# Counting GpSimd's lead over VectorE by column in the gather passes of a graph network

## The chip, the core and the metric

The kernel runs on one core of a Trainium2 chip. The metric is the device time of one execution in microseconds, the median of several runs. The profile is of one execution on the same kind of core, taken by the hardware profiler; its times are microseconds from the start of the span, and it shows each engine's instructions: TensorE (PE, with its weight loads as PEld), VectorE (DVE), ScalarE (ACT), GpSimd (POOL) and SyncE (SP).

## What is computed

The reference is a stack of four graph layers over 6250 nodes of 128 features and 106250 edges sorted by destination node: a graph convolution with batch norm, a filtered convolution over edge attributes, four edge convolutions with a maximum, and two graph convolutions. Each but the filtered one has at its heart the same step, which takes the rows of a node table by the edges' sources and reduces them by destination:

```python
msg = h[src] * norm[:, None]
out = jax.ops.segment_sum(msg, dst, num_segments=n_nodes)
...
agg = jax.ops.segment_max(msg, dst, num_segments=x.shape[0])
```

There are seven such steps: one for the first convolution, four with a maximum, two for the last convolutions.

## The kernel before

The edges are laid out as 128 partitions of T = 832 columns, so that a column holds 128 edges, one in each partition, and a partition's consecutive columns are consecutive edges. A pass (the function `passing`) goes through the 832 columns: for column t, the 128 source rows come in, and VectorE combines them with column t - 1 in one instruction (L1146), a running sum or maximum that starts anew where a new destination begins. Its count of finished columns is the semaphore `reduced`. The results stand in a ring of four blocks of 16 columns (`RUN`, in the tensor `WORK`) and are stored block by block by SyncE (L1210).

The rows of a column come in one of two ways. Of every 32 columns (a half; 64 columns are one round of the loop) GpSimd gathers the first 28, one indirect DMA of 128 rows for each column (L1033). The rows of the last four are made by TensorE, as products of the node table with one-hot matrices that VectorE builds: seven chunks for each half, one after every fourth gathered column (L1124), each followed by 21 matmuls (L1184). The one-hot matrices have two buffers, so VectorE waits where TensorE has not used the one before the last. Only in the first half of a pass are all 32 columns gathered; a pass has 732 gathers, and seven passes 5124.

At the start of a pass ScalarE and VectorE split the node table into three parts for these products (L1081 to L1087, L1107, L1113). VectorE begins with column 0 after that. GpSimd begins to gather as soon as ScalarE has written the first block's indices (`staged`), while the split is still going on.

Each engine runs its own instructions in the order in which they are written. What lets GpSimd go on is in `pool_part`: at the first column of each block c of 16 it waits for the block's indices, for the store of the block's earlier content, and for `reduced` to have come to (c - 1) x 16. `hold` is a wait that is left out when its value is a constant of zero or less; with a value in a register it counts itself too. The landing of column j is signalled by one of 32 semaphores, `landed[j % 32]`, and VectorE waits for it ahead of the column. After the pass GpSimd waits for all stores and then reads the run ends back, one gather for each 128 nodes (L872).

Of the kernel before, what the change touches and what calls it, by code (L numbers as in the profile page):

```python
# [31 lines left out]
HALF = 16  # L32
# [7 lines left out]
SPAN = BUFS * HALF  # L40
ROUNDS = T // SPAN
QUAD = 4
# [16 lines left out]
OWN = 28  # L59
BATCH = (COLS - OWN) * P  # L60
LAST = T // COLS - 1
CHUNKS = 7
PART = NT // CHUNKS
SPREAD = 32
# [4 lines left out]
assert T % SPAN == 0 and SPAN == 2 * SLOTS  # L69
assert SPAN == 2 * COLS and COLS == SLOTS and PART * CHUNKS == NT and QUAD * CHUNKS <= OWN < COLS  # L70
assert ONE + N_PAD < 0x7F00 and BATCH % SPREAD == 0
# [8 lines left out]
def gnn_kernel(nc, x, src, dst, edge_attr, edge_weight, w0, b0, gamma, beta, w_in2f, w_f1, b_f1,  # L80
# [7 lines left out]
    with ctx:  # L88
# [8 lines left out]
        def sem(name, phase=True):  # L97
            s = ctx.enter_context(nc.semaphore(name))
            if phase:
                cleared.append(s)  # L100
            return s

        def wait(eng, s, value):

            if not isinstance(value, int) or value > 0:
                eng.wait_ge(s, value)

        def hold(eng, s, value):


            if not isinstance(value, int) or value > 0:
                eng.wait_ge(s, value)
                if not isinstance(value, int):
                    eng.sem_inc(held[eng.engine], 1)
# [137 lines left out]
        def bank(i, n=1):  # L252
            return banks[i // 2][:, i % 2 * 512:(i % 2 + n) * 512]

        KW = PART * SPREAD // 2
        assert LOW * KW <= 512 and (CHUNKS - LOW) * KW <= 512

# [14 lines left out]
        staged, reduced = sem("staged"), sem("reduced")  # L272
# [293 lines left out]
        def table_row(ap, column):  # L566

            return bass.IndirectOffsetOnAxis(column.bitcast(u32), 0)
# [435 lines left out]
        def passing(maximum, times, pbase, fill=False, back=()):  # L1004
# [17 lines left out]
            def pool_part(pool):  # L1022
                def body(it, first=False):
                    for j in range(SPAN):
                        b, k = j // HALF, j % HALF
                        if k == 0:
                            c = it * BUFS + b
                            hold(pool, staged, c + 1)
                            hold(pool, stored[b], it * 16)
                            hold(pool, reduced, (c - 1) * HALF)  # L1030
                        if j % COLS >= OWN and not (first and j < COLS):
                            continue
                        pool.indirect_dma_start(RUN[:, b, k, :], None, table,  # L1033
                                                table_row(table, stage[:, b, k:k + 1]))\
                            .then_inc(landed[j % SLOTS], 16)
                body(0, first=True)
                pool.addr_align(256, max_nops=8)
                with pool.Fori(1, ROUNDS) as it:
                    body(it)
                for b in range(BUFS):  # L1040
                    pool.wait_ge(stored[b], stored_all[b])
# [14 lines left out]
            def act_part(act):  # L1056
# [4 lines left out]
                def rows_out(m, h):  # L1061
                    act.wait_ge(oh_used, m * CHUNKS)
                    wait(act, e_turned, m - 1)
                    act.copy(TOT[:, h, 0:BATCH], bank(2 + h)[:, 0:BATCH]).then_inc(e_copied, 1)  # L1064
# [30 lines left out]
            def dve_part(dve, st):  # L1095
# [4 lines left out]
                st.did(dve.tensor_copy(bank(6)[:, 0:LOW * KW], KEYS[:, 0:LOW * KW]))  # L1100
                st.did(dve.tensor_copy(bank(7)[:, 0:(CHUNKS - LOW) * KW], KEYS[:, LOW * KW:CHUNKS * KW]))
                st.join()
# [14 lines left out]
                def one_hot(it, h, c):  # L1117

                    n = (it * 2 + h) * CHUNKS + c
                    if c == 0:  # L1120
# [47 lines left out]
            def pe_part(pe):  # L1168
                def turn_rows(m, h):

                    pe.wait_ge(e_copied, m)
                    pe.wait_ge(reduced, (m - 1) * COLS + 1)
                    for q in range(COLS - OWN):
                        i = nc.tensor.transpose(bank(4 + h)[:, q * P:(q + 1) * P], TOT[:, h, q * P:(q + 1) * P],
                                                ident[:])
                    i.then_inc(e_turned, 1)

                def gather_rows(m, h, first=False):

                    for c in range(CHUNKS):  # L1180
                        pe.wait_ge(onehot, (m - 1) * CHUNKS + c + 1)
                        for k in range(PART):
                            for n in range(3):
                                i = nc.tensor.matmul(bank(2 + h)[:, 0:BATCH], PIECES[n][:, c * PART + k, :],  # L1184
                                                     OHOT[:, ((h + 1) * CHUNKS + c) % 2, k, :],
                                                     start=c + k + n == 0,
                                                     stop=c == CHUNKS - 1 and k == PART - 1 and n == 2)
                        i.then_inc(oh_used, 1)
                        if c == 0 and not first:
                            turn_rows(m - 1, 1 - h)  # L1190
# [5 lines left out]
                with pe.Fori(1, ROUNDS) as it:  # L1196
                    for h in range(2):
                        gather_rows(it * 2 + h, h)
                turn_rows(LAST, LAST % 2)
                pe.wait_ge(reduced, T)  # L1200
# [5 lines left out]
            def sp_part(sp):  # L1206
# [12 lines left out]
                def restore(g):  # L1219

                    if "table" in back:
                        sp.dma_start(TBL[:, gsl(g), :], group_rows(table, g)).then_inc(tbl_back[g], 16)
                    if "x" in back:
                        sp.dma_start(X[:, gsl(g), :], group_rows(x_rows, g)).then_inc(x_back[g], 16)
# [24 lines left out]
                if back:  # L1249
                    sp.wait_ge(oh_used, LAST * CHUNKS)  # L1250
                    restore(0)
# [546 lines left out]
```

## Time and profile before

| | us |
|---|---|
| median of 3 runs | 9029.35 (9028.45 to 9029.92) |
| the profiled execution | 9032.55 |
| its span | 9030.8 |
| busy: TensorE | 7422.5 (82%) |
| busy: GpSimd | 6706.2 (74%) |
| busy: VectorE | 5571.8 (62%) |
| busy: ScalarE | 822.7 (9%) |
| gathers of the passes, GpSimd busy | 4917.3, 5124 of them |

The busy shares are means over the whole span. The seven passes lie at about 147 to 1072, 2931 to 3859, 3946 to 4875, 4959 to 5888, 5971 to 6901, 6994 to 7925 and 8013 to 8942 us; between the first two lies the filtered convolution, which works differently. A row of the list of waits gives the time that an engine sat idle, and what ended it; "issue" stands for nothing that the profile shows. A busy piece of a GpSimd gather is the writing of its descriptors; the rows land later.

### The profile page before, as it was taken

How to read it: one execution, taken by the hardware profiler on the slowest of the kernel's cores; microseconds unless marked ns; L12 is line 12 of the kernel's file. 1: busy time of each engine (PE TensorE's matmuls, PEld its weight loads, DVE VectorE, ACT ScalarE, POOL GpSimd, SP SyncE). 2: the span in 40 equal slices, each digit the busy share in tenths (PEclk: the TensorE clock that was granted, in tenths of full speed). 3: DMA queues.
4: the chain of work that ended last, by engine and by line, in shares of the span. 5: the costliest groups of instructions: out<-in, count | busy, mean ns of one | idle time of the engine just before them, and what ended most of it. 6: DMA issues, size and time to landing. Idle time of an engine off the chain costs nothing. (4 is left out here: it accounts for less than half of the span.)

```text
span 9030.8 us, 122361 instructions
## 1 busy us (share of the span) xinstructions
PE 7422.5 (82%) x35457; PEld 4040.5 (45%) x35457; DVE 5571.8 (62%) x11977; ACT 822.7 (9%) x2270; POOL 6706.2 (74%) x6440
## 2 busy tenths in 40 slices
PE   5999658888886899959996899869995899959994
PEld 2444347777775444434443444434443344434442
DVE  6666534444444766656665766656665766666665
ACT  3000021111114000010001000010001000010000
POOL 5777768888883777767777777777776777777776
PEclk8999867777777999979998999979997999979997
DMA  6555635555554333333333333333334333343334
GB/s 237 178 172 176 189 82 77 77 76 77 76 79 102 112 115 113 115 110 116 116 115 115 111 116 111 115 116 115 112 116 141 112 114 113 115 124 116 116 112 145
DMA packets 626104, 1071.11 MB, mean 119 GB/s; under 512 B 150295, under 2 KB 464641, under 8 KB 571275
## 3 DMA queue, kind: packets, MB, share of 16 engines
q0 software_dynamic: 298336, 418.15, 22.2%
q1 hardware_dynamic: 324568, 649.52, 20.8%
q14 instruction: 222, 1.81, 0.1%
q10 hardware_dynamic: 2940, 1.00, 0.1%
q8 instruction: 38, 0.62, 0.0%
HBM read 514.13 MB, written 562.57 MB: 119 GB/s over the span
## 5 line engine op out<-in xcount | busy, mean ns | idle before, releaser
L1033 POOL DMA_INDIRECT WORK<-table,stage x5124 | 4917.3, 960 | 1784.1 <-issue 1540.7
L1184 PE MATMUL bank<-TF,XF 128*128 128x512 bf16 x17150 | 5176.3, 384 | 564.1 <-DVE TF L1124 561.4
L1184 PE MATMUL bank<-TF,Z 128*128 128x512 bf16 x8575 | 3287.6, 383 | 0.0
L1184 PEld LDWEIGHTS bank<-TF,XF 128*128 128x128 bf16 x17150 | 1670.1, 99 | 2664.7 <-DVE TF L1124 497.5
L1124 DVE TENSOR_TENSOR TF<-AF,bank 128x3584 bf16<-128x3584 bf16 x1225 | 2466.8, 2014 | 124.6 <-PE bank L1184 124.3
L1146 DVE SCALAR_TENSOR_TENSOR WORK<-WORK,RESET 128x128 f32<-128x128 f32 x2928 | 1030.9, 352 | 1055.8 <-DMA WORK<-table,stage 825.5
L1352 POOL DMA_INDIRECT acc<-TOT,stage x832 | 1296.0, 1558 | 274.4 <-issue 200.0
L1184 PEld LDWEIGHTS bank<-TF,Z 128*128 128x128 bf16 x8575 | 847.4, 99 | 1037.5 <-issue 45.1
L1146 DVE SCALAR_TENSOR_TENSOR WORK<-WORK,KEEP 128x128 f32<-128x128 f32 x2196 | 772.2, 352 | 793.4 <-DMA WORK<-table,stage 609.7
L1557 DVE SCALAR_TENSOR_TENSOR BASE<-bank,WEIGHT,BASE 128x128 f32<-128x128 f32 x832 | 234.1, 344 | 744.7 <-PE bank L1427 744.7
L1064 ACT COPY TOT<-bank 128x512 f32<-128x512 f32 x175 | 102.4, 585 | 6024.3 <-PE bank L1184 6024.3
L1437 PE MATMUL bank<-BASE 128*128 128x128 f32 x1664 | 321.6, 355 | 281.1 <-ACT TOT L1486 235.5
L1437 PEld LDWEIGHTS bank<-BASE 128*128 128x128 f32 x1664 | 286.5, 259 | 305.1 <-DVE BASE L1537 174.2
L1426 PE MATMUL bank<-WF2G,FT 128*128 128x128 f32 x1664 | 415.6, 341 | 0.0
L1427 PE MATMUL bank<-W21Q,ATT 81*128 81x128 f32 x1664 | 409.5, 337 | 0.0
L1531 DVE SCALAR_TENSOR_TENSOR BASE<-BASE,KEEP,WORK 128x128 f32<-128x128 f32 x832 | 287.7, 346 | 108.5 <-issue 64.5
L1426 PEld LDWEIGHTS bank<-WF2G,FT 128*128 128x128 f32 x1664 | 346.8, 257 | 0.0
L1427 PEld LDWEIGHTS bank<-W21Q,ATT 81*128 81x128 f32 x1664 | 341.3, 253 | 0.0
L1415 PE MATMUL bank<-ATT,W1Q 81*128 81x128 f32 x1664 | 333.4, 362 | 0.0
L1415 PEld LDWEIGHTS bank<-ATT,W1Q 81*128 81x128 f32 x1664 | 283.2, 257 | 66.7 <-issue 65.0
L605 PE MATMUL bank<-ident,FE 128*128 128x128 f32 x392 | 80.8, 358 | 271.8 <-ACT FE L598 149.2
L1537 DVE SCALAR_TENSOR_TENSOR BASE<-bank,SRCF,lower 128x128 f32<-128x128 f32 x832 | 284.9, 342 | 15.9 <-issue 15.8
(256 smaller groups left out, 3301.3 us busy)
## 6 DMA issues: line engine op xcount, KB each, us to landing
run_rows<-WORK SPq DMA_DIRECT2D x357, 1024.0 KB, 4.5
WORK<-table,stage POOLq DMA_INDIRECT x5124, 2.5
fill_rows<-BASE SPq DMA_DIRECT2D x52, 1024.0 KB, 4.2
WORK<-fill_rows SPq DMA_DIRECT2D x104, 512.0 KB
AF<-src_keys SPq DMA_DIRECT2D x175, 128.0 KB, 5.3
table<-TF SPq DMA_DIRECT2D x56, 384.0 KB
WORK<-carry_rows SPq DMA_DIRECT2D x49, 384.0 KB, 7.3
acc<-TOT,stage POOLq DMA_INDIRECT x832, 3.3
```

What stands on the lines that cost most here:

```text
L1033: pool.indirect_dma_start(RUN[:, b, k, :], None, table, table_row(table, stage[:, b, k:k + 1]))\
L1124: dve.tensor_tensor(OHOT[:, (h * CHUNKS + c) % 2, :, :].rearrange("p k (a e) -> p k a e", e=SPREAD), EKEYS[:, 1 - h, :].rearrange("p (a e) ...
L1146: dve.scalar_tensor_tensor(RUN[:, b, k, :], RUN[:, bp, kp, :], scale[:, ds(t, 1)], row, op0, op1).then_inc(reduced, 1)
L1184: i = nc.tensor.matmul(bank(2 + h)[:, 0:BATCH], PIECES[n][:, c * PART + k, :], OHOT[:, ((h + 1) * CHUNKS + c) % 2, k, :], start=c + k + n ...
L1352: pool.indirect_dma_start(acc_dram[a], bass.IndirectOffsetOnAxis(stage[:, h, j % HALF:j % HALF + 1].bitcast(u32), 0), TOT[:, j // QUAD % 2 ...
L1415: m = nc.tensor.matmul(bank(2 + q % 2)[:, j * P:(j + 1) * P], W1Q[:, j, :], ATT[:, q % 4, :], start=True, stop=True)
L1426: nc.tensor.matmul(o, GH[:, q % 2, j * P:(j + 1) * P], WF2G[:], start=True, stop=False)
L1427: m = nc.tensor.matmul(o, ATT[:, q % 4, :], W21Q[:, j, :], start=False, stop=True)
L1437: m = nc.tensor.matmul(bank(1)[:, j * F:(j + 1) * F], SAME[:, q % 4, j, :], MSG[:, q % 2, j, :], start=True, stop=True)
L1531: dve.scalar_tensor_tensor(HX[:, s, :], HX[:, s - 1 if s else 2 * QUAD - 1, :], KEEP[:, ds(t, 1)], FILL[:, h, k, :], ALU.mult, ALU.add)\
L1537: dve.scalar_tensor_tensor(SAME[:, q % 4, j, :], bank(6 + q % 2)[:, j * P:(j + 1) * P], SRCF[:, ds(t, 1)], lower[:], ALU.is_equal, ALU.mul ...
L1557: dve.scalar_tensor_tensor(MSG[:, q % 2, j, :], bank(4 + q % 2)[:, j * F:(j + 1) * F], WEIGHT[:, ds(n * QUAD + j, 1)], HX[:, q % 2 * QUAD ...
```

## The change

The hold on `reduced` is taken out of what happens at each block's first column. In its place, at every fourth column t, GpSimd waits for `reduced` to have come to t - 8. The new hold stands ahead of the test that skips the last four columns of a half, so it is there at column 28 of a half too, where no gather follows. The holds on the indices and on the stores stay where they are.

```diff
+LEAD = 8
...
                             c = it * BUFS + b
                             hold(pool, staged, c + 1)
                             hold(pool, stored[b], it * 16)
-                            hold(pool, reduced, (c - 1) * HALF)
+                        if j % QUAD == 0:
+                            hold(pool, reduced, it * SPAN + j - LEAD)
                         if j % COLS >= OWN and not (first and j < COLS):
                             continue
                         pool.indirect_dma_start(RUN[:, b, k, :], None, table,
```

Here QUAD is 4, SPAN 64, HALF 16, COLS 32 and OWN 28. Two places show it, both in GpSimd's stream. `WORK<-table,stage` is one column's gather, what stands in brackets is waited for, and xN is N alike in a row. First the start of a pass, before:

```order
L1033 DMA WORK<-table,stage 128x128 [waits staged]
L1033 DMA WORK<-table,stage 128x128 x15
L1033 DMA WORK<-table,stage 128x128 [waits staged]
L1033 DMA WORK<-table,stage 128x128 x15
L1033 DMA WORK<-table,stage 128x128 [waits reduced,staged]
```

The same place in the changed kernel:

```order
L1035 DMA WORK<-table,stage 128x128 [waits staged]
L1035 DMA WORK<-table,stage 128x128 x11
L1035 DMA WORK<-table,stage 128x128 [waits reduced]
L1035 DMA WORK<-table,stage 128x128 x3
L1035 DMA WORK<-table,stage 128x128 [waits reduced,staged]
```

The first wait for VectorE has moved from the 33rd gather to the 13th. Second the loop, the second block of a round (columns 16 to 31, of which 12 are gathered), before:

```order
L112 REGISTER_ALU
L112 REGISTER_ALU [waits staged,stored1]
L1033 DMA WORK<-table,stage 128x128 [waits reduced]
L1033 DMA WORK<-table,stage 128x128 x11
L112 REGISTER_ALU
```

The same block in the changed kernel:

```order
L113 REGISTER_ALU
L113 REGISTER_ALU [waits staged,stored1]
L1035 DMA WORK<-table,stage 128x128 [waits reduced]
L1035 DMA WORK<-table,stage 128x128 x3
L113 REGISTER_ALU
L1035 DMA WORK<-table,stage 128x128 [waits reduced]
L1035 DMA WORK<-table,stage 128x128 x3
L113 REGISTER_ALU
L1035 DMA WORK<-table,stage 128x128 [waits reduced]
L1035 DMA WORK<-table,stage 128x128 x3
L113 REGISTER_ALU
L113 REGISTER_ALU [waits reduced]
```

One wait for `reduced` ahead of twelve gathers has become one ahead of each four, and the last row is the wait at column 28, with no gather behind it in this half.

## Rows read from the trace of the kernel before

**Rows 1.** The page's costliest groups: busy us, mean ns | idle before, releaser.

```profile
L1033 POOL DMA_INDIRECT WORK<-table,stage x5124 | 4917.3, 960 | 1784.1 <-issue 1540.7
...
L1124 DVE TENSOR_TENSOR TF<-AF,bank 128x3584 bf16<-128x3584 bf16 x1225 | 2466.8, 2014 | 124.6 <-PE bank L1184 124.3
```

**Rows 2.** GpSimd's waits, whole span: us in total, times, longest us.

```profile
POOL WORK L1033 <- issue: 1540.7, 4968, 14.9
...
POOL WORK L1033 <- DVE WORK L1146: 44.5, 146, 0.3
```

**Rows 3.** Timeline of GpSimd, second pass: start us, us, what, [idle before <-releaser].

```profile
2930.97 1.02 POOL L1033 DMA_INDIRECT WORK<-table,stage  x1 [120.96 <-ACT stage L1059]
...
3855.32 0.95 POOL L1033 DMA_INDIRECT WORK<-table,stage  x1 [0.31 <-issue]
3862.60 0.95 POOL L872 DMA_INDIRECT NR<-run_rows,idx_max  x1 [6.33 <-DMA run_rows<-WORK]
```

**Rows 4.** VectorE's waits in the second pass, 2945 to 3860 us.

```profile
DVE WORK L1146 <- DMA WORK<-table,stage: 205.6, 177, 4.5
```

**Rows 5.** Timeline of GpSimd, the 13th gather of each of the seven passes.

```profile
161.67 0.94 POOL L1033 DMA_INDIRECT WORK<-table,stage  x1 [0.30 <-issue]
...
2946.13 0.95 POOL L1033 DMA_INDIRECT WORK<-table,stage  x1 [0.30 <-issue]
...
3960.95 0.95 POOL L1033 DMA_INDIRECT WORK<-table,stage  x1 [0.30 <-issue]
...
4974.48 0.95 POOL L1033 DMA_INDIRECT WORK<-table,stage  x1 [0.30 <-issue]
...
5986.41 0.95 POOL L1033 DMA_INDIRECT WORK<-table,stage  x1 [0.30 <-issue]
...
7009.56 0.95 POOL L1033 DMA_INDIRECT WORK<-table,stage  x1 [0.30 <-issue]
...
8028.47 0.95 POOL L1033 DMA_INDIRECT WORK<-table,stage  x1 [0.30 <-issue]
```

**Rows 6.** Timeline of VectorE, the first four columns of each pass.

```profile
167.72 1.72 DVE L1146 SCALAR_TENSOR_TENSOR WORK<-WORK,KEEP 128x128 f32<-128x128 f32 x4
...
2950.73 1.72 DVE L1146 SCALAR_TENSOR_TENSOR WORK<-WORK,RESET 128x128 f32<-128x128 f32 x4
...
3965.01 1.74 DVE L1146 SCALAR_TENSOR_TENSOR WORK<-WORK,RESET 128x128 f32<-128x128 f32 x4
...
4978.86 1.70 DVE L1146 SCALAR_TENSOR_TENSOR WORK<-WORK,RESET 128x128 f32<-128x128 f32 x4
...
5991.19 1.71 DVE L1146 SCALAR_TENSOR_TENSOR WORK<-WORK,RESET 128x128 f32<-128x128 f32 x4
...
7014.34 1.71 DVE L1146 SCALAR_TENSOR_TENSOR WORK<-WORK,KEEP 128x128 f32<-128x128 f32 x4
...
8033.23 1.70 DVE L1146 SCALAR_TENSOR_TENSOR WORK<-WORK,KEEP 128x128 f32<-128x128 f32 x4
```

**Rows 7.** Timeline after the first pass: GpSimd's run ends waiting for VectorE.

```profile
1101.43 0.96 DVE L1286 SCALAR_TENSOR_TENSOR XF<-NR,XF 128x768 f32<-128x768 f32 x1
...
1102.66 0.94 POOL L872 DMA_INDIRECT NR<-run_rows,idx_sum  x1 [2.41 <-DVE XF L1286]
```

**Rows 8.** Timeline of VectorE, second pass, columns 4 to 7 and 12 to 15.

```profile
2954.29 1.71 DVE L1146 SCALAR_TENSOR_TENSOR WORK<-WORK,RESET 128x128 f32<-128x128 f32 x4
...
2963.92 1.71 DVE L1146 SCALAR_TENSOR_TENSOR WORK<-WORK,RESET 128x128 f32<-128x128 f32 x4
```

**Rows 9.** The gathers' line, whole span: duration in ns, and landing after issue.

```profile
L1033 POOL DMA_INDIRECT WORK<-table,stage x5124: 942/952/1093, 146.7 to 8938.0; - x198
...
DMA to landing us min/median/max: 2.4/2.5/6.2
```

**Rows 10.** Timeline, fourth pass: columns 532 to 535 on VectorE, column 544's gather.

```profile
5564.07 1.80 DVE L1146 SCALAR_TENSOR_TENSOR WORK<-WORK,RESET 128x128 f32<-128x128 f32 x4
...
5567.00 0.95 POOL L1033 DMA_INDIRECT WORK<-table,stage  x1 [0.30 <-issue]
```

## The prediction

> **What bounds the kernel now.** The page comes first. TensorE is its busiest engine, which invites the reading that matmuls set the time, but the table of costly groups says more about GpSimd: 5124 gathers (seven gather passes of 732) of 0.960 us each [rows 1]. The list of GpSimd's waits is read next. Of the idle time ahead of gathers, nearly all is "issue", in 4968 pieces, which is the fixed pause between one gather and the next; only 146 pauses of 0.3 us are put down to VectorE, and those are no longer than the fixed one [rows 2]. So the hold on `reduced`, the count of columns that VectorE has done, never stops GpSimd in the kernel before. The timeline of the second pass shows what that means: its first gather starts at 2930.97 and its last at 3855.32, 731 steps in 924.35 us, 1.2645 us a step, which is a gather and its 0.30 us pause with nothing else in between [rows 3]. Everything after the pass (stores, GpSimd's own reads of run ends at 3862.60) follows the last gather [rows 3]. VectorE on the other hand waits 205.6 us in this pass for gathers to land [rows 4]. The chain inside a pass is therefore GpSimd's gathers, from the first to the last, without a gap. VectorE and TensorE follow it. An idle microsecond of GpSimd between first and last gather is a microsecond of the kernel, and this decides how the change is to be costed.
>
> **The change, part by part.** It removes the hold at the start of each block of 16 columns, which let GpSimd go on once VectorE was 16 columns behind the block's start (so up to 32 columns ahead at the block's end). It adds a hold at every fourth column t, for `reduced` at t - 8. No gather, transfer or instruction of another engine is added, removed or put into another order; only GpSimd's stream has new waits.
>
> *The start of a pass.* GpSimd begins to gather while VectorE still splits the table into its three parts, so the first columns are always gathered far ahead. Before, 32 columns are free of the hold. Now 12 are: at t = 12 the hold wants `reduced` at 4, the first four columns done. In the second pass GpSimd comes to that gather, its 13th, at 2946.13 [rows 5], and VectorE does its first four columns from 2950.73 for 1.72 us, to 2952.45 [rows 6]. GpSimd has to stand for 6.32 us. The same difference, end of the first four columns less start of the 13th gather, in the seven passes in order: 7.77, 6.32, 5.80, 6.08, 6.49, 6.49 and 6.46 us [rows 5, 6], together 45.4 us. To this comes the time from VectorE's signal to GpSimd's next start. No such wait stands in a pass now; the nearest row is a read of run ends that waited for VectorE: VectorE's instruction ended at 1101.43 + 0.96 = 1102.39 and GpSimd began at 1102.66, 0.27 us [rows 7]. Seven times that is 1.9 us. Sum: 45.4 + 1.9 = 47.3 us. Behind the waiting instruction stand the other 719 gathers of the pass, and behind those the run ends. VectorE needs the held gather only for its 13th column, which it starts at 2963.92 [rows 8]; released at 2952.72, and landed the usual 2.5 us after issue [rows 9], it is there at 2955.2. So the late gather delays nobody at that moment. It costs because GpSimd's remaining work begins 6.6 us later.
>
> *The next holds of the same pass* I cost at nothing, because the first wait has put GpSimd back. At t = 16 GpSimd now arrives at 2952.72 + 4 x 1.2645 = 2957.78 and wants the eighth column, done at 2954.29 + 1.71 = 2956.00 [rows 8]. At t = 24 it arrives at 2967.89 and wants the sixteenth, done at 2963.92 + 1.71 = 2965.63 [rows 8]. Without the first wait both would have stopped it, by less than the first one does; the waits do not add up, the largest counts.
>
> *The rest of the pass.* GpSimd is slower than its followers, so the lead that it starts with is used up and VectorE ends up waiting for landings. There the hold is narrowest at the first column of a half of 32, since GpSimd skips the last four columns of the half before. The closest case I found late in a pass: the first gather of a half starts at 5567.00, and the four columns that its new hold wants end at 5564.07 + 1.80 = 5565.87, 1.13 us earlier [rows 10]. Against a reaction of 0.27 us that leaves 0.86 us, so the hold costs nothing here. If that cover went, each of some 25 halves in seven passes would pay what is missing.
>
> *The extra instructions.* Each round of 64 columns has 12 more holds, 12 x 12 rounds and 11 in the first round, 155 a pass and 1085 in all, each a wait, a count and mostly a register step. Now there are three holds ahead of the first gather of every block, and the list of waits has no idle piece for them beyond the fixed pause [rows 2]. I take zero; the upper bound is that each shows 0.05 us, a sixth of that pause, 54 us.
>
> *A rule that speaks against moving gathers.* The longest of the 5124 gathers took 1.093 us against a median of 0.952 [rows 9], although VectorE's one-hot instruction of 2.014 us ran 1225 times beside them [rows 1]. The Trainium skill, SBUF — State Buffer, section Who interferes with whom, says that descriptors of a GpSimd DMA cannot be written while VectorE runs a two-port performance mode, and come only when that instruction ends. By that rule a gather moved from the split of the table to beside a one-hot could wait 2 us more, five gathers a pass, 70 us in all. The row is against it; it is counted among the rivals.
>
> Sum against the profiled execution: span 9030.8, time 9032.55; 9032.55 + 47.3 = 9079.9. The median of the runs shown is 9029.35, 3.2 us below the profiled execution, so the forecast for the median is 9029.35 + 47.3 = 9076.7, or 0.5% slower.
>
> **Rivals.** *The hold stops GpSimd in every half (slower still).* If the release has to come two gathers ahead (2.5 us) to keep the pace, because an emptied queue is slow to refill, the first gather of a half is late: 2.5 - 1.13 = 1.4 us at the narrowest, and I allow 0.5 us as a mean since most halves have more room. 0.5 x 25 x 7 = 88 us on top: 9165. It decides from the point where the needed head start exceeds 1.13 us. Against it: the 0.27 us reaction. The cost of 1085 holds (up to 54 us, 9131) belongs to the same case, as both show as a slower step than 1.2645. So does a third: a gather that starts beside a one-hot instruction waits for its end, 5 x 2 us x 7 = 70 us, 9147, against which stands the longest gather of 1.093 us [rows 9].
>
> *GpSimd makes the wait good (no change).* The mean gather is 0.960 and the median 0.952 [rows 1, 9]; the excess, 0.008 x 5124 = 41 us, comes from a minority of slow gathers. If these are slow because gathers run far ahead and collide with something, the shorter lead takes the excess away and 47 - 41 = 6 us are left: 9036. For it: slow gathers exist at all. Against it: most of a pass already runs with the lead used up, as VectorE's 205.6 us of waiting shows [rows 4], so the change alters little there.
>
> *GpSimd becomes quicker than that (faster).* If all gathers fell to the shortest of the trace, 0.942 [rows 9], 0.018 x 5124 = 92 us would go: 9029 + 47 - 92 = 8984. Nothing but that one row speaks for it.
>
> *The hold does not bind.* It would need VectorE to have four columns done within the 15.2 us that twelve gathers take; it does so after 21.5 us in the second pass [rows 3, 5, 6]. Time 9029. The order of VectorE's work ahead of its first column is not touched, so I give it almost nothing.
>
> **How the numbers follow.** Forecast 0.82; slower still 0.10 (of it 0.01 for the gathers held by one-hots); no change 0.05 (with the hold that does not bind); faster 0.03. A difference under 0.2%, 18 us, is about what a measurement of this kernel cannot tell from none. So slower 0.92, same 0.05, faster 0.03. The forecast's own spread: reaction between zero and twice 0.27 us, so 45 to 49 us, and a change of the step by up to 0.0025 us either way over 5124 gathers, 13 us: 9062 to 9092. Upward the range takes in the lower half of the slower rival's prices, to 9106; downward no more than the spread.
>
> **What would show it.** In the changed profile, GpSimd's waits should hold seven pieces put down to VectorE of 6 to 8 us, some 47 us together, each ahead of a 13th gather, and nothing longer than the fixed pause later in a pass. The step from the 13th to the last gather should stay at 1.2645 us, and a pass should last 931 us instead of 924. VectorE should begin to wait for landings earlier in a pass, and TensorE to starve earlier with it. If GpSimd shows more than seven long waits, or pauses over 0.31 us at every fourth gather, the slower rival holds; if the step shrinks, the other two.

## The result, and the profile after

The changed kernel takes 9076.57 us (median of 8 runs, 9071.2 to 9081.68) against 9028.9 us before (8 runs, 9023.53 to 9034.69): a ratio of 1.0053, 95% interval 1.0043 to 1.0064. That is 47.7 us slower; 47.3 had been forecast.

The page of the profile after looks almost the same (these are the lines that answer to [rows 1], and the line of VectorE's one-hots):

```profile
span 9084.9 us, 124307 instructions
...
L1035 POOL DMA_INDIRECT WORK<-table,stage x5124 | 4916.1, 959 | 1837.3 <-issue 1483.3
...
L1126 DVE TENSOR_TENSOR TF<-AF,bank 128x3584 bf16<-128x3584 bf16 x1225 | 2466.3, 2013 | 81.8 <-PE bank L1186 81.8
```

The gathers themselves are as long as before. What has grown is the idle time ahead of them, 1837.3 against 1784.1 us. GpSimd's waits, as in [rows 2], say whom it is waited for (us in total, times, longest):

```profile
POOL WORK L1035 <- issue: 1483.3, 4764, 16.3
...
POOL WORK L1035 <- DVE WORK L1148: 152.4, 342, 8.3
```

VectorE now ends 342 pauses. Most of these are the fixed pause of 0.305 us that stands ahead of every gather, before as after, and adds nothing to the difference: 342 x 0.305 = 104.3, and 152.4 - 104.3 leaves 48.1 us of real waiting. Almost all of it is in seven rows of GpSimd's timeline, the 13th gather of each pass, the same gathers as in [rows 5]:

```profile
170.65 0.94 POOL L1035 DMA_INDIRECT WORK<-table,stage  x1 [8.34 <-DVE WORK L1148]
...
2963.66 0.95 POOL L1035 DMA_INDIRECT WORK<-table,stage  x1 [6.89 <-DVE WORK L1148]
...
3986.80 0.95 POOL L1035 DMA_INDIRECT WORK<-table,stage  x1 [6.00 <-DVE WORK L1148]
...
5008.13 0.95 POOL L1035 DMA_INDIRECT WORK<-table,stage  x1 [6.23 <-DVE WORK L1148]
...
6027.40 0.95 POOL L1035 DMA_INDIRECT WORK<-table,stage  x1 [7.06 <-DVE WORK L1148]
...
7056.93 0.95 POOL L1035 DMA_INDIRECT WORK<-table,stage  x1 [7.06 <-DVE WORK L1148]
...
8081.14 0.95 POOL L1035 DMA_INDIRECT WORK<-table,stage  x1 [7.04 <-DVE WORK L1148]
```

The number in brackets is the idle time ahead of the gather. Together they are 48.6 us, less 2.1 for seven fixed pauses: 46.5. VectorE's timeline of the second pass shows what released it:

```profile
2961.68 1.71 DVE L1148 SCALAR_TENSOR_TENSOR WORK<-WORK,RESET 128x128 f32<-128x128 f32 x4
...
2974.81 1.71 DVE L1148 SCALAR_TENSOR_TENSOR WORK<-WORK,RESET 128x128 f32<-128x128 f32 x4
```

The first four columns end at 2963.39, and GpSimd starts 0.27 us later, at 2963.66. The 13th column is done from 2974.81, 11.2 us after its gather was issued, so that gather came in time. VectorE's waits in the pass, as in [rows 4], show where the loss comes out instead:

```profile
DVE WORK L1148 <- DMA WORK<-table,stage: 218.4, 182, 4.7
```

Between 2945 and 3880 us it waits 12.8 us more for landings than before (218.4 against 205.6). Its waits for TensorE to use a one-hot matrix fall at the same time from 19.2 to 13.8 us, so 7.4 us of waiting are left on balance, which is what the pass has grown by. As the prediction said, the waits begin earlier: the first column that waits for its landing is number 36 of the pass (counted from 0), against 82 before, and TensorE's second wait for a one-hot comes 78 us after the pass's first gather, against 143. The last gather of the pass and the next thing that GpSimd does:

```profile
3873.65 0.95 POOL L1035 DMA_INDIRECT WORK<-table,stage  x1 [0.30 <-issue]
3880.93 0.95 POOL L873 DMA_INDIRECT NR<-run_rows,idx_max  x1 [6.33 <-DMA run_rows<-WORK]
```

The last gather starts 931.7 us after the first (2941.91), against 924.35 before [rows 3], and the run ends follow at the same distance, after 6.33 us of waiting in both. First to last, the seven passes are 49.4 us longer. The profiled execution as a whole is 54.1 us longer (9086.65 against 9032.55); the other 4.7 us lie outside these seven rows of gathers, and were not followed further.

### The profile page after: what moved, and what is told of

Read it like the earlier page. It is cut to its first block and busy times, and to the rows that moved or that the text cites. A ratio compares the mean times of both kernels' runs of the same rounds, so it can differ in the third digit from the quotient of the medians.

```text
span 9084.9 us, 124307 instructions
## 1 busy us (share of the span) xinstructions
PE 7432.6 (82%) x35457; PEld 4034.0 (44%) x35457; DVE 5568.8 (61%) x11977; ACT 823.3 (9%) x2270; POOL 6708.3 (74%) x6440
## 5 line engine op out<-in xcount | busy, mean ns | idle before, releaser
L1035 POOL DMA_INDIRECT WORK<-table,stage x5124 | 4916.1, 959 | 1837.3 <-issue 1483.3
```

The lines of the kernel that those rows point to most:

```text
L1035: pool.indirect_dma_start(RUN[:, b, k, :], None, table, table_row(table, stage[:, b, k:k + 1]))\
```

## Experiments

Two theories were set against each other. S: the loss is the one wait at the start of each pass. H: it is the hold within the loop, because it binds there or by its 1085 added instances. The first four kernels ran beside a kernel before at 9028.06 us, the last four, in another series, beside one at 9043.97; each is compared with its own.

### New holds in the loop only

```diff
-                        if j % QUAD == 0:
+                        if first and k == 0:
+                            hold(pool, reduced, (c - 1) * HALF)
+                        if not first and j % QUAD == 0:
                             hold(pool, reduced, it * SPAN + j - LEAD)
```

> The first round of each pass keeps the old holds (32 columns free); the loop has the new hold at every fourth column, t - 8. Theory S (the cost is GpSimd's one wait ahead of the 13th gather of each pass): back to the kernel before, 9029 us, plus up to 4 us where the first round of the loop meets a VectorE that is still within 8 columns (in the trace of before the column 56 that the hold at column 64 wants ended up to 0.44 us after that gather's start). Theory H (the holds of the loop cost, by binding in each half or by their 1008 extra instructions): near the changed kernel, 9070 to 9077.

Measured: 9033.07 us, ratio 1.0007 (0.9998 to 1.0016). The loss of 47 us is gone with the old start, although the loop holds GpSimd at every fourth column. Of the 5.0 us that are left, 3.5 show where they were expected, at the first gather of the loop (column 64) in four of seven passes; in the second pass:

```profile
3007.56 0.95 POOL L1037 DMA_INDIRECT WORK<-table,stage  x1 [1.46 <-DVE WORK L1150]
```

Another 2.3 us are pauses at gathers that have no hold, described at the end. H falls for the steady part of a pass: at no other hold does the trace show a wait for VectorE beyond the fixed pause. In the changed kernel the first wait covers the place at column 64.

### Old holds and one wait at the 13th gather

```diff
                             hold(pool, reduced, (c - 1) * HALF)
+                        if first and j == 12:
+                            hold(pool, reduced, 4)
```

> The kernel before, with one wait added: ahead of the 13th gather of each pass, for VectorE's first four columns. All other holds are the old ones. Theory S: the changed kernel's time, 9029 + 47 = 9076 us, and seven waits of 6 to 8.3 us in GpSimd's list. Theory H: 9029.

Measured: 9071.74 us, ratio 1.0050 (1.0036 to 1.0064), against 1.0053 of the whole change. GpSimd's list of waits:

```profile
POOL WORK L1035 <- DVE WORK L1148: 90.0, 143, 8.3
```

90.0 - 143 x 0.305 = 46.4 us beyond the fixed pauses. One instruction a pass does what the change does.

### The same wait, for twelve columns

```diff
+                        if first and j == 12:
+                            hold(pool, reduced, 12)
```

> As e2, but the one wait is for VectorE's first twelve columns, which end 7.1 us after the first four in every pass (2959.56 against 2952.45 in the second). Theory S: the time moves one for one with that wait, 7 x 7.1 = 50 us more than e2, 9126. If instead the work behind GpSimd could take up a late start, less than that: 9080 to 9100. Theory H: 9029.

Measured: 9123.66 us, ratio 1.0105 (1.0089 to 1.0120), 95.6 us over the kernel before. The list of waits:

```profile
POOL WORK L1035 <- DVE WORK L1148: 134.5, 125, 15.5
```

134.5 - 125 x 0.305 = 96.4 us of waiting. Within the interval of the measurement, some 13 to 14 us either way, the kernel's time follows GpSimd's idle time one for one: 46.4 us cost 43.7 with the wait for four columns, 96.4 cost 95.6 here. No part of the late start is seen to be taken up behind it.

### The same number of holds with a lead of 28

```diff
-LEAD = 8
+LEAD = 28
```

> The changed kernel with LEAD = 28: the same hold at every fourth column, all its instructions in place, but so far ahead of VectorE that it never has to stop GpSimd. Theory S: 9029 us. If the 1085 added holds cost by being there: up to 54 us more, 9040 to 9083. Theory H by binding holds: 9029 as well.

Measured: 9029.41 us, ratio 1.0000 (0.9991 to 1.0009). The longest wait for VectorE is the fixed pause:

```profile
POOL WORK L1035 <- DVE WORK L1148: 125.9, 413, 0.3
```

At this lead 150 holds a pass are added, 144 in the loop and 6 in the first round, 1050 in all. They are hidden where, as here, the wanted column is done long before: by the interval each costs at most 8 ns (0.0009 x 9028 / 1050).

### A lead of 12

```diff
-LEAD = 8
+LEAD = 12
```

> The changed kernel with LEAD = 12: the first wait is then ahead of the 17th gather. GpSimd comes there four steps (5.06 us) later than to the 13th, so of the 45.4 us 45.4 - 7 x 5.06 = 10.0 are left, and 1.9 of reaction: theory S gives 12 us, 9028 + 12 = 9040. If a lead of 12 columns cost anything later in a pass: more than 9045.

Measured: 9056.67 us, ratio 1.0016 (1.0007 to 1.0025), 12.7 us over its kernel before. The wait has moved to the 17th gather. Its hold follows one on the indices, and in three of the seven passes the profile puts the wait down to "issue". The second pass is one of them, GpSimd's timeline and then VectorE's:

```profile
2952.24 0.95 POOL L1035 DMA_INDIRECT WORK<-table,stage  x1 [0.30 <-issue]
2955.89 0.95 POOL L1035 DMA_INDIRECT WORK<-table,stage  x1 [2.70 <-issue]
```

```profile
2953.09 1.72 DVE L1148 SCALAR_TENSOR_TENSOR WORK<-WORK,RESET 128x128 f32<-128x128 f32 x4
```

The seven waits come to 15.9 us beyond the fixed pauses, 4.0 more than the 11.9 worked out (10.0 and 1.9 of reaction), as GpSimd begins 0.75 to 1.07 us after VectorE's four columns here, not 0.27.

### A lead of 16

```diff
-LEAD = 8
+LEAD = 16
```

> The changed kernel with LEAD = 16: the first wait is ahead of the 21st gather, 10.1 us after the 13th, when VectorE has its four columns: no wait, 9028. If it is the lead within the loop that costs: about halfway between LEAD = 28 and LEAD = 8, 9040 to 9060.

Measured: 9042.39 us, ratio 1.0001 (0.9992 to 1.0011). GpSimd's list of waits:

```profile
POOL WORK L1035 <- DVE WORK L1148: 114.0, 374, 0.3
```

No wait, no loss that the runs can tell, and no halfway point between the leads of 28 and 8: the loss ends where the wait at the start ends.

### A lead of 4

```diff
-LEAD = 8
+LEAD = 4
```

> The changed kernel with LEAD = 4. Two terms. At the start the wait moves to the 9th gather, 5.06 us longer: 45.4 + 35.4 + 1.9 = 83 us. In every half the hold now wants the group of four columns just gathered, where the room was 1.1 to 2 us with LEAD = 8: by the trace of before the last column of that group ends some 1.9 us after the half's next gather would start, 2.2 with the reaction: 2.2 x 25 x 7 = 385 us, and the other groups of a half 0.2 us each, 144 x 7 x 0.2 = 200. Together 9028 + 83 + 385 to 585, so 9500 to 9700, and GpSimd's list of waits full of VectorE. If the hold binds at the start alone: 9111.

Measured: 9632.84 us, ratio 1.0655 (1.0639 to 1.0672), 588.9 us. Now the hold does bind in every half. One such place, GpSimd's timeline and then VectorE's:

```profile
3136.68 0.95 POOL L1035 DMA_INDIRECT WORK<-table,stage  x1 [0.30 <-issue]
3140.33 0.95 POOL L1035 DMA_INDIRECT WORK<-table,stage  x1 [2.69 <-DVE WORK L1148]
```

```profile
3139.19 0.35 DVE L1148 SCALAR_TENSOR_TENSOR WORK<-WORK,RESET 128x128 f32<-128x128 f32 x1 [0.60 <-DMA WORK<-table,stage]
```

The half's last gathered column has to land and be done (3139.54) before GpSimd may start the next half's first gather, and it starts 0.79 us after that. Of the terms, the start was right (81.9 us beyond fixed pauses, 83 worked out). The halves' first gathers wait 480.7 us in 168 places, 2.86 each, where 2.2 had been expected; the longer reaction, 0.5 us, makes up most of the difference. The other groups wait about 26 us and not 200, which fits a stop at the start of the half that puts GpSimd back for the rest of it, as the first wait of a pass does. With 13.4 us of pauses at gathers that have no hold (described at the end) that is 602 us of waiting, against 588.9 us measured.

### One gather fewer in each half

```diff
-            return T // COLS if k < OWN else 1
+            return T // COLS if k < OWN - 1 else 2 if k < OWN else 1
...
-                        if j % COLS >= OWN and not (first and j < COLS):
+                        if (j % COLS >= OWN and not (first and j < COLS)) or (j % COLS == OWN - 1 and not first):
                             continue
...
-                        else:
+                        elif slot < OWN - 1 or first:
                             dve.wait_ge(landed[slot], base[slot] + it * 32 + 16 * (h + 1))
```

> The kernel before, with the gather of the 28th column of every half left out from the second round of each pass on (VectorE takes what stands in that column's place): 2 x 12 x 7 = 168 gathers fewer, nothing else. If GpSimd's unbroken row of gathers is what a pass lasts: 168 x 1.2645 = 212 us less, 8816. If TensorE or VectorE holds the pass: no change, or a small part of it. At 27 gathers a half takes GpSimd 34.1 us, still above seven chunks of 21 matmuls at 4.53 us and 0.45 for the transposes, 32.2.

Measured: 8843.21 us, ratio 0.9777 (0.9762 to 0.9792), 200.8 us less. The gathers' line, durations in ns (min/median/max), against [rows 9]:

```profile
L1033 POOL DMA_INDIRECT WORK<-table,stage x4956: 942/955/1095, 147.0 to 8749.9; - x199
```

168 gathers fewer give back 1.20 us each, 95% of a step of 1.2645. The remaining ones are a little longer, 962.2 ns in the mean (4768.5 us over 4956) against 959.7 [rows 1]; 2.5 ns x 4956 is 12 us, about what is missing. GpSimd's row of gathers is what a pass lasts, while TensorE is the busiest engine of the page.

## Why the prediction was right, and where a step of it was not

- **The number.** The difference of the medians came out at 47.7 us where 47.3 had been forecast, which is closer than the measurement can tell: its interval is 39 to 58 us. In the profiled execution the start of a pass was 0.8 us below its term, the rest of it 2.9 above, and 4.7 us outside the gathers stood in no term. That the total fell so near is in part luck.
- **The bound.** That GpSimd gathers without a gap, and that its idle time is the kernel's, is shown three times: by the wait for four columns, by the wait for twelve, and by the gathers left out.
- **The start of a pass.** The seven waits were worked out at 47.3 us; they were 46.5. The reaction, taken from a read of run ends, was 0.27 us in all seven. What differs are the third and fourth pass, 0.4 us shorter each, where VectorE began a little sooner.
- **The next holds at nothing.** In the second pass the gathers after the 13th follow at the fixed pause, that of column 16 with its hold too (the second row):

```profile
2964.91 0.95 POOL L1035 DMA_INDIRECT WORK<-table,stage  x1 [0.30 <-issue]
...
2968.68 0.95 POOL L1035 DMA_INDIRECT WORK<-table,stage  x1 [0.30 <-issue]
```

  The largest wait counts, and they do not add up. The run with the new holds in the loop alone shows the same from the other side: without the first wait the hold at column 64 does stop GpSimd.
- **The rest of the pass: the step that missed.** The working said that in the loop the hold would leave 0.86 us to spare at its narrowest, the first column of a half, by a reaction of 0.27 us, and that no pause there would be longer than the fixed one. The reaction in the loop is 0.78 us, so of the 1.13 us that it had found only 0.35 were cover. Nor was that the closest place. In the trace before, column 100 of the first pass has 0.68 us, GpSimd's timeline and then VectorE's:

```profile
262.52 0.94 POOL L1033 DMA_INDIRECT WORK<-table,stage  x1 [0.30 <-issue]
```

```profile
261.49 0.35 DVE L1146 SCALAR_TENSOR_TENSOR WORK<-WORK,KEEP 128x128 f32<-128x128 f32 x1 [0.86 <-DMA WORK<-table,stage]
```

  It is the second group of its half, and its hold wants the last gathered column of the half before, column 91. After, it is the one place in the loop where VectorE stops GpSimd: the gathers of columns 91 and 100, then VectorE's column 91.

```profile
264.81 0.95 POOL L1035 DMA_INDIRECT WORK<-table,stage  x1 [0.30 <-issue]
...
272.76 0.94 POOL L1035 DMA_INDIRECT WORK<-table,stage  x1 [1.92 <-DVE WORK L1148]
```

```profile
271.63 0.35 DVE L1148 SCALAR_TENSOR_TENSOR WORK<-WORK,KEEP 128x128 f32<-128x128 f32 x1 [3.62 <-DMA WORK<-table,stage]
```

  VectorE stood 3.62 us for the landing of column 91 and began it 6.8 us after the gather's start, against a landing after 2.5 us as a rule [rows 9]; why it was late is not shown. The column was done at 271.98, where GpSimd would have begun at 271.15, and the reaction of 0.78 us came on top. That costs 1.6 us, in one pass of seven. At every other hold of the loop that has a gather behind it the wanted column is done 1.18 us or more ahead of the gather's start, so at least 0.40 us were left. Six further pauses, not at a hold of the change, add 1.3 us. The term was taken as 0 and measured 2.9 us. More than seven long waits had been named as the sign of the slower rival; there is an eighth, but it is a single one and costs 1.6 us, not 88.
- **The extra instructions at nothing.** Shown by the lead of 28, for holds whose column is done long before.
- **The rule against moved gathers.** The Trainium skill, SBUF — State Buffer, section Who interferes with whom, lets a GpSimd DMA's descriptors wait for the end of a VectorE instruction in a two-port mode. The same section says that `tensor_tensor` has no such mode. The trace agrees: in the kernel after, the longest gather is 1.095 us against 1.093 before [rows 9], beside one-hots of 2.013 us, and the gathers behind the 13th follow at the fixed pause. The one-hot is a TENSOR_TENSOR [rows 1], so the prediction turned the rule on an instruction without that mode, and the 70 us that hung on it did not come.
- **The rivals.** The hold that stops GpSimd in every half is a real mechanism: it came with a lead of 4, and at the place that was named, though not by a head start of 2.5 us: VectorE was late, and the reaction of 0.78 to 0.89 us came on top. With 8 it stays clear by 0.40 us, but for the one place above. That GpSimd makes the wait good was not seen: the step from the 13th to the last gather is 1.2656 us in the second pass after and 1.2645 before. That the hold does not bind holds for a lead of 16 or more, by the runs at 16 and 28.

## What to carry to other kernels

The busiest engine need not be the bound: here an engine at 74%, whose instructions follow each other within a pass at one fixed pause, was the path, and a wait put into its stream cost its full length. A limit on how far such an engine may run ahead is costed first at the place where its follower is furthest behind, here the start of the pass, and of the successive waits there only the largest counted. A lead has a floor too: in the loop 8 columns were free but for one late landing, and with 4, where the wait meets work just issued, it cost in every half.

## What the runs showed of the hardware

- GpSimd's reaction, from the end of the wanted column to the start of the gather, differs with the form of the wait. One wait for a constant, ahead of the gather: 0.27 us, in all 29 of the kernel after, the two runs with one wait and the run with a lead of 4. The hold in the loop, with its value in a register and its own count behind it: 0.78 to 0.89 us, in 272 waits of the run with a lead of 4. The hold at column 16 with two waits (lead of 12): 0.75 to 1.07 us. What in the form makes the difference is not shown. When the column is done early enough, none of this shows.
- Some pauses stand ahead of gathers that have no hold at all: ahead of the 146th gather of a pass, 0.32 to 0.61 us in five of seven passes after, 0.32 to 0.97 in six of seven with the new holds in the loop only, and with a lead of 4 in all seven; there, in the second pass:

```profile
3258.00 0.95 POOL L1035 DMA_INDIRECT WORK<-table,stage  x1 [1.61 <-issue]
```

  Others stand ahead of the 318th (the first pass after) and the 490th (all seven with a lead of 4), 172 gathers apart each time. The kernel before has none, nor have the runs with one wait or with leads of 12 and more. A reading that fits, and is not shown, is that something in GpSimd's stream takes about 1.3 us there and is hidden as long as enough gathers wait to be run; what it is stays open.
- The lead acts in two ways. At the start of the passes the wait grows as the lead shrinks: none with 28 and 16, 15.9 us with 12, 46.5 with 8, 81.9 with 4. In the loop it is a step: no wait with 12 or more, 1.6 us with 8, 507 with 4. The whole cost is nothing that the runs can tell with 28 and 16, 13 us with 12, 48 with 8 and 589 with 4.
